# Issue order of the value products in a fused attention and expert kernel: two key tiles in a row in place of one

## The edit

The value product of key tile 0 moves from slot 2 to slot 4, where it stands right ahead of that of tile 1; the one of tile 2 moves from slot 6 to slot 0 of the next group, right ahead of that of tile 3. The matmuls are the same, and so is their order among each other. One wait of ScalarE is added ahead of the copy of the result to `oT`, on the transfer that reads the buffer's denominators.

```diff
@@ take_o (ScalarE)
                 if u >= 2:
+
                     act.wait_ge(o_stored[u % 2], 16 * (u // 2))
+                    act.wait_ge(den_in[u % 2], 16 * (u // 2))
                 nc.scalar.copy(oT[:, u % 2, :], ps_pv[:]).then_inc(o_out, 1)
@@ body (TensorE)
                         if u + 2 < G:
                             score(u + 2, p)
                         if p == 0 and u > 0:
+                            pv(u - 1, NT - 2)
                             pv(u - 1, NT - 1)
-                        if p in (2, 4, 6):
-                            pv(u, p // 2 - 1)
+                        if p == NP // 2:
+                            for kt in range(NT - 2):
+                                pv(u, kt)
                         for name, b in units(i, g, p):
                             misc(name, b)
@@ after the last batch (TensorE)
             for i in range(B):
                 body(i)
+            pv(G - 1, NT - 2)
             pv(G - 1, NT - 1)
```

## The program it belongs to

```python
# x, ctx_1024: (8, 512, 256) float32; 16 heads of 16
x = x + xattn(layernorm(x), ctx_1024, wq, bq, wk, bk, wv, bv, wo, bo)
x = x + ffn(layernorm(x), Wg, bg, W1, b1, W2, b2)      # 8 experts, top 2, hidden 512

# xattn
scores = jnp.einsum('bhqd,bhkd->bhqk', q, k) * scale
attn = jax.nn.softmax(scores, axis=-1)
out = jnp.einsum('bhqk,bhkd->bhqd', attn, v)
...
return out @ wo.T + bo
```

## The kernel as it stood

| | before |
|---|---|
| time, median of 3 runs | 915.59 us (913.4 to 921.0) |
| time of the profiled execution | 915.22 us |
| its span | 913.5 us |
| TensorE matmul busy | 780.5 us (85%), 4721 instructions |
| VectorE busy | 628.1 us (69%) |
| ScalarE busy | 455.2 us (50%) |
| value products L1242: matmul busy | 141.2 us, 1024 instructions |

### Its profile

One profiled execution on the slowest core, in us unless ns is written; L12 is line 12 of the kernel. 1 busy time (PEld: TensorE's weight loads), 2 busy tenths in 40 slices (PEclk: granted clock), 3 DMA queues, 4 the chain that ended last, 5 costly groups with the idle time before them and its releaser, 6 DMA issues. The chain is left out here.

```text
span 913.5 us, 17876 instructions
## 1 busy us (share of the span) xinstructions
PE 780.5 (85%) x4721; PEld 468.1 (51%) x4722; DVE 628.1 (69%) x1119; ACT 455.2 (50%) x675; POOL 375.5 (41%) x345
## 2 busy tenths in 40 slices
PE   4779899999999999999999887423999999999993
PEld 2334333444444344444444332222988888888883
DVE  2386577688787687797787876274766676666763
ACT  2137566665765675765666645221444443344431
POOL 6305214426446356257135043313244444444343
PEclk9959999999999999999999988655999999999997
DMA  5754566567568566476375522254244444444430
GB/s 163 191 131 126 173 175 198 137 194 219 155 191 250 142 176 224 116 222 200 101 227 168 132 90 95 83 196 132 42 70 71 77 73 69 68 76 71 70 61 5
DMA packets 89964, 122.45 MB, mean 134 GB/s; under 512 B 15808, under 2 KB 52768, under 8 KB 89648
## 3 DMA queue, kind: packets, MB, share of 16 engines
q1 hardware_dynamic: 76464, 104.62, 39.8%
q0 software_dynamic: 13440, 17.09, 11.0%
HBM read 64.57 MB, written 57.35 MB: 133 GB/s over the span
## 5 line engine op out<-in xcount | busy, mean ns | idle before, releaser
L837 DVE TENSOR_REDUCE negm<-ring 128x2 f32<-128x1024 f32 x256 | 310.6, 1223 | 98.4 <-PE ring L1216 96.7
L757 ACT ACTIVATE probs<-ring 128x1024 f32<-128x1024 f32 x256 | 258.5, 1024 | 89.2 <-PE ring L1229 88.6
L681 POOL DMA_INDIRECT out<-y_sb,xs x72 | 111.9, 1554 | 170.2 <-DMA out<-y_sb,xs 91.2
L1242 PE MATMUL ps_pv<-probs,v_aug 128*32 128x512 f32 x1024 | 141.2, 624 | 5.2 <-ACT probs L757 5.2
L1216 PE MATMUL ring<-k_st,q_st 64*128 64x512 f32 x512 | 111.3, 433 | 27.1 <-ACT probs L757 18.9
L1229 PE MATMUL ring<-q_st,k_st 64*128 64x512 f32 x512 | 127.2, 495 | 6.4 <-DVE negm L837 5.8
L1229 PEld LDWEIGHTS ring<-q_st,k_st 64*128 64x128 f32 x512 | 48.7, 187 | 90.0 <-issue 64.4
L580 POOL DMA_INDIRECT xs_dram<-xg,rows x64 | 66.1, 1032 | 68.3 <-DVEq L1000 50.4
L1385 PE MATMUL ring<-w_hi,hT_hi 128*128 x288 | 86.9, 302 | 0.1
L1147 DVE TENSOR_TENSOR h_pre<-ring,b_sb 128x512 f32<-128x512 f32 x72 | 49.8, 691 | 50.2 <-PE ring L1367 40.2
L1385 PE MATMUL ring<-w_lo,hT_hi 128*128 x288 | 81.6, 283 | 0.0
(11 more groups left out here) (151 smaller groups left out, 1239.5 us busy)
## 6 DMA issues: line engine op xcount, KB each, us to landing
k_st<-k_dram SPq DMA_DIRECT2D x64, 192.0 KB
q_st<-q_dram SPq DMA_DIRECT2D x64, 192.0 KB
xs<-xs_dram SPq DMA_DIRECT2D x72, 132.5 KB, 2.6
k_dram<-qk_hi SPq DMA_DIRECT2D x32, 256.0 KB, 2.6
q_dram<-qk_hi SPq DMA_DIRECT2D x32, 256.0 KB, 2.9
o_dram<-oT SPq DMA_DIRECT2D x32, 256.0 KB, 3.4
kv<-in_ctx SPq DMA_DIRECT2D x8, 512.0 KB, 3.6
x_all<-in_x SPq DMA_DIRECT2D x8, 512.0 KB, 4.5
```

The source lines that it names most:

```text
L681: pool.indirect_dma_start(out=out, out_offset=bass.IndirectOffsetOnAxis(ap=xs[:, k, TOKEN:TOKEN + 1].bitcast(I32), axis=0), in_=y_sb[:, k ...
L757: nc.scalar.activation(probs[:, kt, 2 * jp:2 * jp + 2, :], ring[st_op(u, p) % RINGS][:], ACT.Exp).then_inc(exp_done, 1)
L837: nc.vector.tensor_reduce(negm[:, v % 2, 2 * jp:2 * jp + 2, kt], ring[mx_op(v, p) % RINGS][:], AX.X, ALU.max, negate=True).then_inc(max_fr ...
L1242: mm = nc.tensor.matmul(ps_pv[2 * DH * j:2 * DH * (j + 1), :], v_aug[:, kt, HPG * g + j, :], probs[:, kt, j, :], start=(kt == 0), stop=(kt ...
```

## On the chip

Change in run time: +1.8%.

| | before | after |
|---|---|---|
| time, median of 10 runs | 917.07 us (913.4 to 923.7) | 934.94 us (929.74 to 938.69) |
| ratio to before | | 1.0184, 95% interval 1.0149 to 1.022 |
| profiled execution, its span | 915.22 us, 913.5 us | 936.87 us, 935.2 us |
| TensorE matmul busy | 780.5 us | 800.7 us |
| VectorE, ScalarE busy | 628.1, 455.2 us | 625.1, 454.9 us |

The change makes the kernel 1.8% slower, about 18 us. The same 4721 matmuls keep TensorE busy for 20 us longer. In the profiled executions attention ends 21.6 us later (the last copy of a result to `oT` starts at 572.98 us before and at 594.55 us after), and what follows takes the same time: the spans differ by 21.7 us.

The account below looks back on a forecast made before the run. TensorE was taken to set the pace in attention. About 5 us saved (40 x 0.12) and 5 us lost (24 x 0.2) about cancel, leaning slightly to a gain: 913 us, between 904 and 923 us.

Parts of the forecast that it names:

- The cost of a second product in a row: On TensorE, a second value product right behind the first adds 0.85 to 0.90 us in place of 1.00 us.
- the even 0.12 us of the sum: Slots that keep a projection, transposes or other work save 0.10 to 0.15 us per moved product: 40 x 0.12 = 5 us.
- those with little or nothing else: Slot 6 of a batch's first and third groups, slot 2 of the last: 24 x 0.2 = 5 us lost.
- the two small terms: 5 us saved in slots keeping other work, 5 us lost in nearly empty ones; they about cancel, leaning slightly to gain.
- 0.65 us had been estimated: In nearly empty slots, taking the product out returns only some 0.65 us, as the ring waits for a 1024 ns exponential.
- The price of the bare slot 6 of a first group: A product taken out there loses 0.2 us: some 0.65 us back against 0.85 to 0.90 us put in elsewhere.
- The added wait: ScalarE's wait is for a transfer of two groups earlier and costs nothing.
- The strongest way to the other side: TensorE starves 0.3 us more in each of 64 half groups, about 930 us; slower by over 1% had chance 0.18.

## Afterwards

### Why the prediction was wrong

The prediction was 913 us with a range of 904 to 923 us, and the kernel took 934.94 us, 1.84% more than before. The step that failed is a silent assumption: the prediction read TensorE's granted clock of 0.99 off the trace of before and priced every term of its sum at that clock. The change itself moves the clock.

**The main cause: TensorE's clock falls to half behind the slots that lost their product.** At the end of a batch's first group, slots 6 and 7 now hold scores alone. TensorE passes them quickly, waits 0.58 and 1.07 us for VectorE's maxima, and is busy for 1.84 of 3.50 us; before the change it waited there once, 0.85 us, and was busy for 2.65 of 3.50 us at a clock of 1.00. The granted clock then falls from 1.00 to 0.50 for 3.4 us, and the pair of value products in that stretch takes 3.35 us in place of 1.92 us. With two throw-away matmuls in just these slots TensorE was busy for 3.58 of 3.70 us, the clock stayed at 1.00, and the kernel took 925.9 us, ratio 1.0102 in place of 1.0184, though it did more work; over 22 groups in mid-run it took 356.93 us against 370.52 us for the change and 357.93 us before. The same matmuls put where TensorE has other work left these falls in place, and the kernel took 949.46 us. The Trainium skill, page "TensorE: Matmul & The Clock Gate", section "A second HAM failure mode: psum-queue depth-cycling", describes another kernel, in bf16, whose TensorE idles briefly between groups of matmuls as it cycles through PSUM buffers, often enough for its clock to swing between half and full; the trace of the changed kernel agrees, with waits of 0.58 and 1.07 us for a PSUM ring ahead of a clock of 0.50.

**The size of it.** From 60 us to the end of attention the trace has 28.1 us at half clock before and 76.6 us after. The added 48.5 us can cost at most half, 24.2 us, and attention grew by 21.6 us. In the 22 groups of mid-run (batches counted from 0, from the second group of batch 1 to the third of batch 6) there are nine half-clock stretches (falls) after and three before. Of the six more, four lie behind the bare slots 6 and 7 of a first group and two behind the gating matmuls at the end of a fourth group. At no more than 1.7 us each (half of 3.4), the six are at most 10.2 of the 12.6 us lost there, and the four at the bare slots at most 6.8; yet the throw-away matmuls, in the bare slots alone, ended all nine. At least 2.4 us are not the clock: each of the four first groups with a fall took 17.0 to 17.2 us in place of 14.8 to 15.0 us, about 0.6 us beyond what a fall can cost. The last part of attention, where the next batches' projections are missing and TensorE has little else, grew by 7 to 8 us at a clock of 0.77 in place of 0.91. No run changed that part by itself, so its share is read from the trace and not shown by an experiment. With the products of tiles 2 and 3 alone issued together this part took only 78.3 us, against 83.1 us for the whole change and 75.5 us before, though that kernel lost nearly as much in all.

**The cost of a second product in a row was right.** The prediction estimated 0.85 to 0.90 us in place of 1.00 us; the trace after has 1.86 us for a pair, 0.86 us for the second.

**The gain from slots that keep other work was not the even 0.12 us of the sum.** With tiles 2 and 3 alone issued together, the second group of batch 3 took 17.07 us in place of 17.20 us, as forecast. With tiles 0 and 1 alone issued together it took 17.50 us, 0.30 us lost where a gain was forecast; why is not shown. The prediction also counted slot 6 of the third group among those with little or nothing else. It keeps four transposes, and taking the product of tile 2 out of it gained 0.14 us (17.22 us in place of 17.36 us) where 0.2 us of loss were forecast.

**The forecast that the two small terms cancel was right for one half of the change only.** With tiles 0 and 1 issued together and no other product moved, the kernel took 917.79 us, ratio 0.9995 (0.9964 to 1.0026). In slot 2 of a fourth group 0.74 us came back where 0.65 us had been estimated. With only tiles 2 and 3 issued together it took 933.38 us, ratio 1.0179, within the intervals all of the loss.

**The price of the bare slot 6 of a first group was too low.** The prediction put the loss at 0.2 us for a product taken out of slot 6 of the first group, and had ScalarE's exponential as the limit. It is VectorE that holds the ring of three PSUM buffers there: it is busy for 3.47 of 3.50 us, with routing and layernorm work beside the maxima. With this product moved in first groups only, first groups without a half-clock stretch took 14.71, 15.69 and 15.15 us (batches 1, 3 and 6) against 14.60, 14.83 and 14.74 us: 0.11, 0.86 and 0.41 us lost. In batch 3 that is the whole 0.86 us of a second product in a pair, so next to nothing came back from the slot it left: the waits for VectorE there grew from 0.85 us to 1.77 us (0.64 and 1.13 us). That kernel took 924.59 us, ratio 1.0053.

**The added wait was priced rightly.** With it alone the kernel took 918.31 us, ratio 1.0002.

**The strongest way to the other side was near in time and wrong in kind.** It had TensorE starve for 0.3 us more in each half group, 930 us in all (its own sum, 64 x 0.3 = 19.2 us, on the 915.59 us before gives 934.8 us). If that were so, tiles 0 and 1 issued together would by themselves have cost half of the loss; they cost nothing.

**What stays open.** When exactly the clock falls. With the product moved in first groups alone, only one first group of mid-run was followed by a fall in the trace, though the slots were just as bare: after the same waits of 0.64 and 1.13 us the clock fell in batch 4 and stayed at 1.00 in batch 3. And the clock also falls behind the gating matmuls at the end of a fourth group, which are 8 columns wide and during which TensorE reads as busy (3.50 of 3.50 us): in the kernel before behind every second batch of mid-run, in the changed one behind every batch, with the throw-away matmuls in the starved slots behind none, though nothing was changed at that place. The falls of the changed kernel recur 68.3 us apart (behind first groups at 204.8, 273.0, 341.3 and 409.6 us), and its batches take 67.8 to 68.1 us; with the throw-away matmuls in the starved slots a batch takes 64.7 to 64.8 us. The time at which a gap comes may play a part beside what is in it; no run shows this.

### What to carry to other kernels

Before moving work out of a slot of a tuned TensorE schedule, find the engine that limits that slot: if it isn't TensorE, the work was filling a wait, and putting it elsewhere can cost its full price. Then ask whether the new gaps are followed by a lower granted clock; read that clock stretch by stretch and not as one mean, since the price of a gap can land on the matmuls behind it. A few throw-away matmuls in the suspected gap are a cheap test: if the kernel gets faster with more work and its trace shows the clock back at 1.00 behind them, the clock was at least a part of the loss. Here the same matmuls in slots with other work made it slower, so put them in both places.

### What the runs showed of the hardware

- The clock of TensorE fell for 3.4 us at a time even though no single wait ahead of the fall was longer than 1.07 us, and the engine had been busy for 7.50 of 7.50 us just before these waits. The same two waits (0.64 and 1.13 us) came ahead of a fall in one batch of a run and ahead of a clock of 1.00 in another.
- A high busy time ahead doesn't rule a fall out: with TensorE shown busy for 3.50 of 3.50 us, 1.95 us of it on 16 matmuls of 8 columns each, the clock fell right behind.
- At half clock a pair of value products took 3.35 to 3.41 us in place of 1.92 us, and all this time counts as busy: matmul busy time rose by 20 us with the number of matmuls unchanged.
